# Two expert stages and a last combine: weights of 14 experts loaded ahead, sums moved from TensorE to VectorE

**Profile.** One profiled execution on the slowest core, in us unless ns is written; L12 is line 12 of the kernel. 1 busy time (PEld: TensorE's weight loads), 2 busy tenths in 40 slices (PEclk: granted clock), 3 DMA queues, 4 the chain that ended last, 5 costly groups with the idle time before them and its releaser, 6 DMA issues.

```text
span 1512.0 us, 19094 instructions
## 1 busy us (share of the span) xinstructions
PE 1097.7 (73%) x6776; PEld 654.5 (43%) x6776; DVE 500.4 (33%) x1533; ACT 709.4 (47%) x921; POOL 385.5 (25%) x336
## 2 busy tenths in 40 slices
PE   5878677776878678574499886577767244988878
PEld 3533233222322132132398775244344224977755
DVE  7742422542123123015132221363736231322210
ACT  2368989995999598570043332230303011433310
POOL 3000000042002302302454543006142343544420
PEclk9879889987999799696699998797778686989979
DMA  9960000011000100004199997413120004999955
GB/s 356 393 243 1 1 1 1 15 67 40 1 15 35 50 15 14 4 0 144 44 259 272 254 250 200 138 56 135 72 79 12 19 3 114 284 258 247 246 141 178
DMA packets 94926, 176.13 MB, mean 116 GB/s; under 512 B 13118, under 2 KB 46879, under 8 KB 94832
## 3 DMA queue, kind: packets, MB, share of 16 engines
q1 hardware_dynamic: 71216, 146.48, 31.5%
q0 software_dynamic: 23616, 28.44, 8.7%
HBM read 107.30 MB, written 83.72 MB: 126 GB/s over the span
## 4 chain that ended last, share of the span: by engine, by line
PE 21%; DMA 12%; issue 10%; DVE 4%; another core or an unknown queue 4%; ACT 1%; DVEq 1%; SPq 1%; POOL 0%; POOLq 0%; ACTq 0%
DMA WD<-in_wd 10%; PE PS L1249 7%; PE PS L1259 4%; PE PS L1286 4%; PE PS L1308 2%; PE PS L1237 1%; PE PS L1188 1%; PE PS L1287 1%; SPq L1053 1%; PE PS L1175 1%; DMA XE<-expert_in 1%; DMA GB<-expert_out 1%; DMA expert_out<-ob,yidx 0%; POOL expert_out L1140 0%
## 5 line engine op out<-in xcount | busy, mean ns | idle before, releaser
L287 POOL DMA_INDIRECT expert_in<-xp,didx x192 | 187.2, 975 | 770.4 <-DVE didx L274 584.4
L653 ACT ACTIVATE PR<-PS 128x1024 f32<-128x1024 f32 (+3 forms) x320 | 274.9, 927 | 107.3 <-PE PS L552 41.7
L658 ACT ACTIVATE PR<-PR 128x2048 f32<-128x2048 f32 (+3 forms) x160 | 270.9, 1695 | 0.0
L1140 POOL DMA_INDIRECT expert_out<-ob,yidx x128 | 180.7, 1411 | 204.0 <-ACT ob L1408 162.9
L561 PE MATMUL PS<-PR,V 128*32 128x512 f32 (+3 forms) x1280 | 171.0, 601 | 83.3 <-ACT PR L658 80.4
L1249 PE MATMUL PS<-XT,WGU 128*88 128x96 f32 x2048 | 202.6, 255 | 35.1 <-DMA WD<-in_wd 31.5
L1249 PEld LDWEIGHTS PS<-XT,WGU 128*88 128x88 f32 x2048 | 195.3, 164 | 59.2 <-DMA WD<-in_wd 45.3
L549 PE MATMUL PS<-QT,KT 96*128 96x512 bf16 (+3 forms) x640 | 181.9, 380 | 48.7 <-ACT PR L653 42.7
L1259 PE MATMUL PS<-WD,ha 88*96 88x256 f32 x512 | 133.7, 383 | 0.7 <-DVE ha L1592 0.4
L549 PEld LDWEIGHTS PS<-QT,KT 96*128 96x128 bf16 x640 | 59.6, 104 | 163.6 <-ACT PR L653 117.8
L1590 DVE SCALAR_TENSOR_TENSOR gta<-gth,PS 88x192 f32<-88x192 f32 x128 | 44.8, 350 | 244.2 <-ACT gth L1398 200.9
(11 more groups left out here) (226 smaller groups left out, 1195.5 us busy)
## 6 DMA issues: line engine op xcount, KB each, us to landing
WGU<-in_wgu SPq DMA_DIRECT2D x128, 352.0 KB
WD<-in_wd SPq DMA_DIRECT2D x128, 176.0 KB
expert_out<-zero SPq DMA_DIRECT2D x2, 8256.0 KB, 50.3
GB<-expert_out SPq DMA_DIRECT2D x32, 512.0 KB, 3.9
expert_in<-zero SPq DMA_DIRECT2D x2, 7776.0 KB, 39.3
XE<-expert_in SPq DMA_DIRECT2D x32, 486.0 KB
normed<-xp SPq DMA_DIRECT2D x8, 512.0 KB, 2.9
expert_in<-xp,didx POOLq DMA_INDIRECT x192
```

What stands on the lines that cost most here:

```text
L287: pool.indirect_dma_start(out=buf_d[f], out_offset=bass.IndirectOffsetOnAxis(ap=didx[b][:, r, j:j + 1], axis=0), in_=xp[b][:, r, :], in_of ...
L653: act.activation(PR[:, n % 3, 2 * pr:2 * pr + 2, cols(c, s):CW], PS[:, S0 + 2 * pr:S0 + 2 * pr + 2, cols(c, s):CW], ACT.Tanh, scale=1.0 / ...
L658: act.activation(PR[:, n % 3, :, lo:CW], PR[:, n % 3, :, lo:CW], ACT.Exp, scale=SOFT_CAP).then_inc(exp_done, 1)
L1140: pool.indirect_dma_start(out=y_d[f], out_offset=bass.IndirectOffsetOnAxis(ap=yidx[:, n % 4, j:j + 1], axis=0), in_=ob[:, i % EU, :], in_o ...
```

**Timings so far.**

| | us |
|---|---|
| median of 3 runs | 1523.27 |
| lowest and highest | 1521.45, 3858.98 |
| the profiled execution | 1513.75 |
| span of its trace | 1512.0 |
| TensorE busy in the span | 1097.7 (73%) |
| ScalarE busy | 709.4 (47%) |
| VectorE busy | 500.4 (33%) |
| GpSimd busy | 385.5 (25%) |

**Computes.**

```
x = x + attention(layernorm(x))      # 16 heads, 4 key/value heads, causal, soft cap 50
x = x + ffn(layernorm(x))            # mixture of experts, first pass
x = x + recurrence(layernorm(x))     # gated linear recurrence over the rows
x = x + ffn(layernorm(x))            # the same mixture of experts, second pass
```

```
out = einsum('ecm,ehm->ech', silu(g) * u, Wd).reshape(E*C, H)
y   = sum(out[slot].reshape(T, K, H) * topk_w[..., None], axis=1)
y   = y + shared
```

**Change tried.** The weights of experts 0 to 13 get buffers of their own in both stages, and only experts 14 to 63 go through the ring of eight. Ten of the 14 buffers lie in a new tile `spare_space`, which also takes `GB` and the five tiles of the recurrence (at other times), four lie in `shared_space`. SP loads the ring's first eight (now experts 14 to 21) where it loaded experts 0 to 7. The ten follow at once for stage 0, and after the last recurrence for stage 1 (`first_spare`); the four follow when the last chunk's routing and shared expert have been computed (`first_spare2`). The inputs of groups 3 to 6 are issued ahead of the stage's first ring load.

In the last combine each chunk's results go to a place of their own (`GB`, the ring's WGU, the ring's WD, and `GB` again for the fourth, after the sums of the first have been made), so the loads of three chunks are issued without a wait between them. VectorE adds the four places of each row in SBUF and adds them to `X`; TensorE only makes the overflow matmuls, into two pairs of PSUM banks in turn, and VectorE adds these last. The combine after stage 0 stays as it was.

```diff
+SPARE, SPARE2 = 10, 4
+EX = SPARE + SPARE2
+WF = CH * 2 * M + 2 * C
...
-        GB = keep("GB", [P, CT, NACC * C])
+        spare_space = keep("spare_space", [P, SPARE * WF])
+
+        GB = place_at(0, NACC).rearrange("p (r n) -> p r n", r=CT)
...
+        def expert_weights(i):
+            f, e = i // E, i % E
+            if e < EX:
+                wgu, wd = first_weights(e)
+                return wgu, wd, first_ld[e], 32 * (f + 1)
+            j = f * (E - EX) + e - EX
+            return WGU[:, j % EU, :, :], WD[:, j % EU, :, :], w_ld[j % EU], 32 * (j // EU + 1)
...
+                if e >= EX and j >= EU:
+                    before_f, before_e = (j - EU) // (E - EX), EX + (j - EU) % (E - EX)
+                    sp.wait_ge(down_psum, before_f * E + before_e + 1)
+                sp.dma_start(wgu, wgu_d[e]).then_inc(loaded, 16)
+                sp.dma_start(wd, wd_d[e]).then_inc(loaded, 16)
+
+            def first_spare(f):
+                if f:
+                    sp.wait_ge(x3_ready, NC)
+                    sp.wait_ge(sum_psum, CT * NC)
+                    sp.wait_ge(combined, NC)
+                for e in range(SPARE):
+                    weights(f * E + e)
+
+            def first_spare2(f):
+                sp.wait_ge(tw_psum, NC * (f + 1) - K0)
+                sp.wait_ge(shared_act, (NC * (f + 1) - K0) * SC)
+                for e in range(SPARE, EX):
+                    weights(f * E + e)
...
-                for e in range(EU, E):
+                for h in range(3, (EX + EU - 2) // EH + 2):
+                    inputs(f, h)
+                for e in range(EX + EU, E):
...
-                    if n:
+                    if f == 0 and c:
                         sp.wait_ge(sum_psum, CT * (n - 1) + r + 1)
+                    if f and c == 0:
+                        sp.wait_ge(sum_psum, CT * (NC - 1) + r + 1)
+                    if f and c == NC - 1:
+                        sp.wait_ge(late_summed, 1)
...
             for q in range(EU):
-                weights(q)
+                weights(EX + q)
+            first_spare(0)
             sp.dma_start(wab[:], wab_d).then_inc(wab_loaded, 16)
             store_normed(sp, K0)
+            first_spare2(0)
             last_slots(0)
             experts(0)
             results(0, 0)
             for q in range(EU):
-                weights(E + q)
+                weights(E + EX + q)
             for c in range(1, NC):
                 results(0, c)
-            for c in range(NC):
+            for c in range(NC - 1):
                 store_normed(sp, NC + c)
+            first_spare(1)
+            store_normed(sp, NC + K0)
+            first_spare2(1)
             last_slots(1)
             experts(1)
-            results(1, 0)
-            results(1, 1)
             for c in range(NC):
-                if c + 2 < NC:
-                    results(1, c + 2)
+                results(1, c)
+            for c in range(NC):
                 sp.wait_ge(combined, NC + c + 1)
...
+            def combine_late(c):
+                if c >= 2:
+                    pe.wait_ge(combined, NC + c - 1)
+                elif c == 0:
+                    pe.wait_ge(xt_ready, NH * 2)
+                    pe.wait_ge(o95_loaded, 32)
+                    pe.wait_ge(out_copied, 2 * E)
+                for r in range(CT):
+                    acc = PS[:, 4 * (c % 2) + r // 2, (r % 2) * C:(r % 2 + 1) * C]
+                    last = pe.matmul(acc, WovT[:, (CT * c + r) * P:(CT * c + r + 1) * P], O95[:], start=True, stop=True, skip_group_check=True)
+                last.then_inc(late_psum, 1)
...
+            def combine_late(c):
+                rows = late_results[c]
+                for r in range(CT):
+                    dve.wait_ge(late_ld[c][r], 16)
+                    tables = rows[:, r, :].rearrange("p (j q n) -> p j q n", j=NACC // 2, q=2)
+                    dve.tensor_tensor(tables[:, :, 0, :], tables[:, :, 0, :], tables[:, :, 1, :], ALU.add)
+                dve.drain()
+                dve.tensor_tensor(rows[:, :, 0:C], rows[:, :, 0:C], rows[:, :, 2 * C:3 * C], ALU.add)
+                dve.drain()
+                xc = X[:, CT * c:CT * (c + 1), :]
+                dve.tensor_tensor(xc, xc, rows[:, :, 0:C], ALU.add).then_inc(late_summed, 1)
+                dve.drain()
+                dve.wait_ge(late_psum, c + 1)
+                xf = xc.rearrange("p r n -> p (r n)")
+                dve.tensor_tensor(xf, xf, PS[:, 4 * (c % 2):4 * (c % 2) + 2, :].rearrange("p b n -> p (b n)"), ALU.add).then_inc(combined, 1)
```

More of the change, by code:

```diff
@@ L171, in hybrid_kernel @@
         w_ld = [sem(f"expert_weights{i}") for i in range(EU)]
+        first_ld = [sem(f"first_weights{x}") for x in range(EX)]
         x_ld = [sem(f"expert_inputs{i}") for i in range(2)]
@@ L176, in hybrid_kernel @@
         y_ld = [sem(f"y_loaded{i}") for i in range(CT)]
+        late_ld = [[sem(f"late_loaded{c}_{i}") for i in range(CT)] for c in range(NC)]
+        late_psum, late_summed = map(sem, ("late_psum", "late_summed"))
         o95_loaded, sum_psum, combined = map(sem, ("o95_loaded", "sum_psum", "combined"))
@@ L1021, in hybrid_kernel @@
         WGU = keep("WGU", [P, EU, CH, 2 * M])
-        WD = keep("WD", [MH, EU, 2, C])
+        WD_space = keep("WD_space", [P, EU * 2 * C])
+        WD = WD_space[0:MH, :].rearrange("p (e m c) -> p e m c", e=EU, m=2)
         XE = keep("XE", [CAP, 2, EH, RW])
@@ L1030, in hybrid_kernel, with place_at, first_weights @@
         yidx = keep("yidx", [CAP, 4, EH], U32)
-        GB = keep("GB", [P, CT, NACC * C])
-        O95 = keep("O95", [E, C])
[L1033 to L1037, removed]
+        spare_space = keep("spare_space", [P, SPARE * WF])
+        def place_at(i, n):
+            return spare_space[:, i * CT * C:(i + n) * CT * C]
+        GB = place_at(0, NACC).rearrange("p (r n) -> p r n", r=CT)
+        xr = place_at(NACC, 1).rearrange("p (r c) -> p r c", r=CT)
+        xrT, ra_, ia_, qa_ = (place_at(NACC + i, 1).rearrange("p (h n) -> p h n", h=CH) for i in range(1, 5))
+        def first_weights(x):
+            space, at = (spare_space, x * WF) if x < SPARE else (shared_space, (x - SPARE) * WF)
+            return (space[:, at:at + CH * 2 * M].rearrange("p (h m) -> p h m", h=CH),
+                    space[0:MH, at + CH * 2 * M:at + WF].rearrange("p (m c) -> p m c", m=2))
+        def expert_weights(i):
[5 more added lines that the diff above has]
+            return WGU[:, j % EU, :, :], WD[:, j % EU, :, :], w_ld[j % EU], 32 * (j // EU + 1)
+        O95 = keep("O95", [E, C])
+        result_width = CT * NACC * C
+        late_results = [GB, WGU[:].rearrange("p e h m -> p (e h m)")[:, 0:result_width].rearrange("p (r n) -> p r n", r=CT),
+                        WD_space[:, 0:result_width].rearrange("p (r n) -> p r n", r=CT), GB]
         hc = keep("hc", [P, CH])
@@ L1049, in weights @@
             def weights(i):
[L1050 to L1054, removed]
+                wgu, wd, loaded, _ = expert_weights(i)
+                f, e = i // E, i % E
+                j = f * (E - EX) + e - EX
+                if e >= EX and j >= EU:
[15 more added lines that the diff above has]
+                    weights(f * E + e)
             def inputs(f, h):
@@ L1242, in gate_up @@
                     i, h = f * E + e, e // EH
-                    pe.wait_ge(w_ld[e % EU], 32 * (i // EU + 1))
+                    wgu, _, loaded, count = expert_weights(i)
+                    pe.wait_ge(loaded, count)
                     pe.wait_ge(xt_ready, f * NH + h + 1)
@@ L1248, in gate_up @@
                         for hh in range(CH):
-                            last = pe.matmul(PS[0:MH, 4 + e % 2, j * CAP:(j + 1) * CAP], WGU[:, e % EU, hh, MH * j:MH * (j + 1)],
+                            last = pe.matmul(PS[0:MH, 4 + e % 2, j * CAP:(j + 1) * CAP], wgu[:, hh, MH * j:MH * (j + 1)],
                                              XT[:, h % 2, e % EH, hh, :], start=(hh == 0), stop=(hh == CH - 1))
@@ L1257, in down @@
                         pe.wait_ge(out_copied, i - 1)
+                    wd = expert_weights(i)[1]
                     for m in range(2):
-                        last = pe.matmul(PS[0:CAP, 6 + e % 2, 0:C], ha[:, e % 2, m, :], WD[:, e % EU, m, :],
+                        last = pe.matmul(PS[0:CAP, 6 + e % 2, 0:C], ha[:, e % 2, m, :], wd[:, m, :],
                                          start=(m == 0), stop=(m == 1))
@@ L1350, in _ @@
             for c in range(NC):
-                combine(1, c)
+                combine_late(c)
         @block.scalar
```

15 lines of the change are left out of this document (8 added, 7 removed).

**Effect.** The edit saved 3.2% of the run time.

The changed kernel takes **1469.61 us** (median of 10 runs, 1461.61 to 1476.16) against 1520.4 us for the kernel before in the same session. The ratio is 0.9678, 95% interval 0.9645 to 0.9711: 3.2% faster. The forecast was 1479.7 us. The profiled execution took 1472.14 us with a span of 1470.4 us, 41.6 us under the span of before.

What follows compares the result with a forecast made beforehand. Full DMA engines bound the expert stages, TensorE the last combine. Gains of 20.6 (early weights) and 23.0 us (tail), 43.6 together, off the 1523.27 us median gave 1479.7 us; own range 1466 to 1491, 8 in 10 1457 to 1501.

Steps and rivals of the forecast that it cites:

- The early weights: Expert stages: 14 loads leave each stage, so expert 57 lands earlier; gain 10.5 and 10.1 us, 20.6 together.
- The first stall: Expert stages: TensorE's first wait for weights moves from expert 25 to about 38.
- The rule "3.08 us of DMA for 2.33 of TensorE": Expert stages: each early expert saves a 3.08 us load but starts the ring's loads 2.33 us of TensorE time later.
- The loads ahead of the stages: Before each expert stage: the 14 moved loads end before the last slot's store, so they cost nothing.
- The price of an uncovered load: Before each expert stage: if the cover were gone, each further load would cost 1.9 us.
- The tail: Last combine: DVE sets the pace at 6.4 us per chunk, result loads land in time; gain 23.0 us.
- The step from the profile to the timed runs: Whole kernel: the median's 9.5 us above the profiled execution was taken as the same for both kernels.
- TensorE takes over: Rival, expert stages: smaller load demand is met, no stall is left; stage gain 48.9, time 1451.4 us; chance 0.12.
- The lead given back: Rival, expert stages: pace becomes 3.37 us per load or worse, only the tail gains; 1500.3 us; chance 0.09.
- The tail paced by transfers: Rival, last combine: result loads move at 178 GB/s, 2.94 us each; gain 2.0, time 1500.7 us; chance 0.05.
- Late stages: Rival, before the stages: moved loads delay both starts, 53.2 us come on and 43.6 go; 1532.9 us; chance 0.04.

Runs made afterwards that it cites:

- x4_spread: Changed kernel with the 14 own buffers given to experts 8, 12, ..., 60, ring starting with 0 to 7, inputs issued two experts later: 1447.15 us, ratio 0.9531.
- x11_five_inputs: Changed kernel with five own buffers instead, for experts 8, 20, 32, 44, 56, ring starting with 0 to 7, inputs issued as in the kernel before: ratio 0.9674.
- x1_tail_only: Kernel before with only the last combine changed; weights go through the ring of eight as before: ratio 0.9845.
- x5_four_in_front: Changed kernel with each stage's four late loads issued after the last slot's store, right ahead of the first inputs: ratio 0.9834.
- x6_no_pair_sums: Changed kernel without the four 128x512 additions per chunk of the last combine, leaving out two of each row's four places: ratio 0.9669.
- x7: Changed kernel with a place of its own for the fourth chunk's results too, so no result load waits for sums: ratio 0.9719.
- x8_spread_ten: Changed kernel with ten own buffers, for experts 8, 14, ..., 62, ring starting with 0 to 7, inputs issued two experts later: ratio 0.9631.
- x10_ten_inputs: x8_spread_ten with the inputs issued as in the kernel before, behind the ring load of expert 4g - 3: ratio 0.9576.

**Why the prediction held, and where it did not.**

1. **The early weights.** Predicted 10.5 and 10.1 us per stage; the profile gives 9.57 twice, and the mean over ten such stages is 9.6. That the two are equal is chance: single stages of those ten are 156.2 to 166.8 us long. In the changed kernel the 36 ring loads up to expert 57 take (899.70 - 789.50) / 36 = 3.06 us each in stage 0 and (1411.36 - 1297.80) / 36 = 3.15 in stage 1, where 3.05 and 3.08 were used. The windows show the 33 us without weight loads that the step charged, and x4_spread shows it from the other side: where the loads start at once, the stalls are gone. The first stall, forecast near expert 38, came at expert 37 in both stages. The rule "3.08 us of DMA for 2.33 of TensorE" (0.75) came out as 0.68. It holds only with the early experts in front, where the later start takes 2.33 back: spread, a load is worth some 2.5 by x11_five_inputs, with a scatter that leaves the rule's 3.08 open.
2. **The loads ahead of the stages cost nothing: right.** The last slot's store of stage 0 moved by 0.04 us, and from gate_up(63) of stage 0 to the last slot's store of stage 1 it is 335.9 us, 1.0 more than before and 1.7 less than in x1_tail_only, which has no such loads. The first turn follows the store by 6.24 and 6.76 us, where it was 6.76 and 6.63. x5_four_in_front shows that the cover is real. The price of an uncovered load, 1.90, was too low: 2.2 to 2.6 us, as SP's own issuing stood in no term.
3. **The tail.** Predicted gain 23.0, measured 22.3 in the span. DVE's pace was forecast at 6.4 us per chunk and is 6.32; the fourth block of chunk 0 is added 8.77 us after the first issue instead of 7.8, a loss of 1.0, of which the faster chunks give 0.24 back (35.8 for 35.1). The loss is one late block: the third is added 2.25 us after the second, the others 1.28 and 1.27 apart. In the eight other runs with the same last combine the tail is 34.8 to 35.3 us long. The 0.08 us for each drain, for which the prediction names no row, are the gaps of 0.07 to 0.09 us between DVE's sums of one chunk. That the loads land in time is shown by x6_no_pair_sums, with the 1.28 us per load that the earlier trace rows gave. The Trainium skill (DMA: Bandwidth & Descriptors, "Why a DMA increments its semaphore by 16 and not by 1") ties the number of engines that a copy uses to its slowest dimension. The prediction read 285 and 410 GB/s as agreeing with that, but the DMA share beside them is 0.96 and 1.02: fewer engines at work on the weights would show as a lower share, so they can explain little of the lower rate, and only WD, 176 of 528 KB, has 88 rows. Why the weights move more slowly stays open; no run here changed a tile's rows.
4. **The step from the profile to the timed runs failed.** "I take the difference as the same for both kernels": before's profiled execution lay 6.6 us below its median of 1520.4 (9.5 below the median first shown), after's 2.5 above its own. On the level of the profiles the forecast (1513.75 - 43.6 = 1470.2) misses by 2.0 us; this step misses by 12.0 the other way. Stages that wait for transfers differ from one execution to the next (stage 1 of kernels with the same weights: 156.2 to 166.8 us; the ten runs of the changed kernel: 1461.6 to 1476.2), so one profiled execution is not the median. The medians differ by 50.8 us and the profiled executions by 41.6; the 9.2 between are the same 6.6 and 2.5.
5. **The rivals.** TensorE takes over: not in this kernel, but in x4_spread. The lead given back: no, expert 57 is earlier against the stage's start in both stages. The tail paced by transfers: no (x6, x7). Late stages: no (point 2); x5 shows that they would have been late without the cover.

What stays open: why weights and results move at different rates with the engines full, why the pace of the loads varies between executions, and how much of an own load's share of inputs and results goes with it.

**What to carry to other kernels.**

Extra buffers for a stream that paces a stage belong between the items of the ring, not ahead of them: 14 in front saved 9.6 us per stage, the same 14 spread through it 26, down to TensorE's own pace, as the weight loads start with the stage. A moved load is free only while something else holds the next stage's start, and one row (the store that opens the stage) shows if it does. A time forecast from one profile of a transfer-paced kernel should carry the spread between executions, some 10 us here.

**What the runs showed of the hardware.**

A short wait of TensorE can cost more than its length. In stage 1 of x8_spread_ten one wait of 3.0 us made the stage 149.3 - 142.7 = 6.6 us longer. Two gate_ups behind it, and the windows around it:

```profile
1397.74 2.77 PE L1304 MATMUL PS<-XT,WGU 128*88 128x96 f32 x16
...
1401.69 1.49 PE L1304 MATMUL PS<-XT,WGU 128*88 128x96 f32 x16
...
1380.00:1394.00 14.00, 11.69 (x108) 10.39 (x106) 4.46 (x14) 5.18 (x13) 8.45 (x6) 1.00 1.07 250
1394.00:1400.00 6.00, 5.30 (x27) 4.71 (x28) 0.23 (x2) 1.34 (x3) 0.64 (x1) 0.54 0.96 255
1400.00:1405.00 5.00, 5.00 (x42) 4.38 (x41) 1.41 (x4) 1.59 (x4) 2.18 (x2) 0.86 0.95 205
1405.00:1410.00 5.00, 5.00 (x51) 4.56 (x50) 1.64 (x6) 2.46 (x6) 2.82 (x2) 1.00 0.89 233
```

The granted clock is 1.00 ahead of the wait, 0.54 behind it, near the lower of its two levels (1.2 GHz), and 0.86 in the next window; gate_up takes 2.77 us in that stretch instead of 1.49, and is back at 1.49 some 7 us after the wait. In stage 0 of x10_ten_inputs one wait of 2.6 us cost 5.0. The length of the wait does not settle it: behind waits of 1.65 and 2.05 us in the kernel before gate_up takes 2.63 and 2.49 us, behind waits of 2.27 and 1.82 us in the changed kernel's stage 1 it takes 1.55. A stage without waits repeats to 0.01 us (142.72 twice), and stages with them scatter by 10.
